# Diagonal score blocks computed once and decayed on GpSimd; the attention result stored transposed with its sums

### What does this kernel compute?

```python
# x: 8 x 1024 x 256; 16 heads of 16; sa, ca, ga, sb, cb, gb from silu(c) @ wmod
h = _layernorm(x) * (1 + ca) + sa
q, k, v = h @ W_q, h @ W_k, h @ W_v
latent_kv = (k + v) @ W_down_kv                      # 64 wide
k_rec, v_rec = latent_kv @ W_up_k, latent_kv @ W_up_v
scores = einsum('bhqd,bhkd->bhqk', q, k_rec) / sqrt(256)
scores = scores * exp(-0.01 * abs(t[:, None] - t[None, :]))   # decay by distance, on the score
attn = softmax(scores)                               # 8 x 16 heads x 1024 x 1024
x = x + ga * ((attn @ v_rec) @ W_o)
h = _layernorm(x) * (1 + cb) + sb
gate, y = fp4_linear(h, w_gate), fp4_linear(h, w_up) # FF = 704; inputs and weights rounded to FP4 by blocks of 16
x = x + gb * fp4_linear(silu(gate) * y, w_down)
```

### Which lines change?

The diagonal block is computed once, in the "low" version without the maxima rows, for four heads into side_ps one step ahead. ScalarE copies it to SBUF, GpSimd multiplies it by a 128x128 table of decay and subtracts the row maxima, and ScalarE writes its exponential straight into the probabilities. The maxima are for this stored to DRAM and read back broadcast to 128 partitions, 1 MB for each half of a unit. The two diagonal matmuls of each scores tile go, as do the VectorE limits and the GpSimd additions, and the exponential leaves out a diagonal block at the first or last place of the half. The transposes of the result, the reciprocals and the divisions leave the attention stage; the result and its sums are stored transposed by SyncE's queue. The feed setup inverts all sums at once (128x1024), and the feed loads the result and the inverses, multiplies them on GpSimd and projects without transposing.

```diff
+    diag = sb("diag", [P, 2, UH, P], F32)
+    shift = sb("shift", [P, 2, UH, HALF], F32)
...
+            if unit > 0:
+                sp.wait_ge(shift_loaded[1], 16 * unit)
+            sp.dma_start(t["max_whole"], max_whole[:]).then_inc(max_stored, 16)
+
+        def load_shift(unit, hf):
+            sp.wait_ge(max_stored, 16 * (unit + 1))
+            if unit > 0:
+                sp.wait_ge(diag_shifted, 2 * DIAG * (unit - 1) + DIAG * (hf + 1))
+            sp.dma_start(shift[:, hf], t["max_whole"].rearrange("(h c) q -> h (c q)", c=TILES)[
+                :, hf * HALF:(hf + 1) * HALF].unsqueeze(0).broadcast_to([P, UH, HALF])).then_inc(shift_loaded[hf], 16)
...
+        def store_out(unit, hf):
+            b, u, n = unit // UNITS, unit % UNITS, 2 * unit + hf
+            queries = slice(hf * HALF, (hf + 1) * HALF)
+            sp.wait_ge(out_copied, n + 1)
+            for h in range(UH):
+                sp.dma_start(t["attn_t"][b, u * UH + h, :, queries],
+                             out_t[h * VW:h * VW + HD, n % OUTS, :]).then_inc(out_stored[n % OUTS], 16)
+            sp.dma_start(t["sums"][b, u * UH:(u + 1) * UH, queries],
+                         out_t[HD:P:VW, n % OUTS, :]).then_inc(out_stored[n % OUTS], 16)
+
+        def step(unit):
+            nonlast = unit < UNITS * B - 1
+            if unit > 0:
 
                 sp.wait_ge(exp_done, SCORE_TILES * unit)
-            if not (last and u >= UNITS - 2):
-                load_low(b if u < 2 else b + 1, (u + 2) % UNITS)
-            if not (last and u == UNITS - 1):
-                load_up(b if u < UNITS - 1 else b + 1, (u + 1) % UNITS)
-                load_max_rows(unit + 1, (u + 1) % UNITS)
+                sp.wait_ge(diag_copied, 2 * DIAG * unit)
+                load_shift(unit, 1)
+            if nonlast:
+                load_up((unit + 1) // UNITS, (unit + 1) % UNITS)
+                if unit > 0:
+                    sp.wait_ge(pv_done, STEPS * unit)
+                load_v((unit + 1) // UNITS, (unit + 1) % UNITS)
+            if unit > 0:
+                store_out(unit - 1, 1)
+            store_out(unit, 0)
+            if nonlast:
+                load_max_rows(unit + 1, (unit + 1) % UNITS)
+                load_shift(unit + 1, 0)
+            if unit + 3 < UNITS * B:
+                load_low((unit + 3) // UNITS, (unit + 3) % UNITS)
...
-        def add_diagonal(b, u, g):
-
-            unit, at = UNITS * b + u, g % DIAG * P
-            count = held(pool, diagonals_before(unit, g + 1))
-            pool.wait_ge(minus_ones_set, UNITS + 2)
-            pool.wait_ge(up_exp_done, count)
-            nc.gpsimd.tensor_tensor(probs[:, g % PROBS, :, at:at + P], probs[:, g % PROBS, :, at:at + P],
-                                    up_probs[:, g % 2], ALU.add).then_inc(diag_added, 1)
-
-        def store(b, u, hf):
-            n = 2 * (UNITS * b + u) + hf
-            pool.wait_ge(out_ready, n + 1)
-            pool.dma_start(t["attn"][b, hf * HALF:(hf + 1) * HALF, u * UH * HD:(u + 1) * UH * HD].rearrange(
-                "(c p) n -> p c n", p=P), out_n[:].rearrange("p c h d -> p c (h d)")).then_inc(out_stored, 16)
-
-        def unit_steps(b, u, first):
+        pool.wait_ge(const_loaded, 16)
+        pool.wait_ge(minus_ones_set, UNITS + 2)
+
+        def decay_diagonal(unit, g):
+            n = diagonals_before(unit, g)
+            pool.wait_ge(diag_copied, n + 1)
+            if n > 0:
+                pool.wait_ge(diag_shifted, n)
+            nc.gpsimd.tensor_tensor(diag[:, g % 2], diag[:, g % 2], diag_decay[:].unsqueeze(1).broadcast_to([P, UH, P]),
+                                    ALU.mult).then_inc(diag_decayed, 1)
+
+        def shift_diagonal(unit, g):
+            n, hf, at = diagonals_before(unit, g), g // TILES, g % DIAG * P
+            pool.wait_ge(diag_decayed, n + 1)
+            pool.wait_ge(shift_loaded[hf], 16 * (unit + 1))
+            nc.gpsimd.tensor_tensor(diag[:, g % 2], diag[:, g % 2], shift[:, hf, :, at:at + P],
+                                    ALU.subtract).then_inc(diag_shifted, 1)
...
-            pe.transpose(turned_max,
-                         max_parts[:].rearrange("p t n -> p (t n)"), ident_bf[:]).then_inc(max_turn_ready, 1)
+            if unit > 0:
+                pe.wait_ge(diag_copied, 2 * DIAG * unit - DIAG)
+            pe.transpose(turned_max, max_parts[:].rearrange("p t n -> p (t n)"), ident_bf[:])
+            pe.transpose(turned_whole, row_max[:, unit % 2], w["ident"][:]).then_inc(max_turn_ready, 1)
...
             if is_diagonal(g):
-                at = score_ps[:, i % 2, turn - q0:turn - q0 + P]
-                pe.matmul(at, low[1][u][:, h, ks], low[0][u][:, h, ks], start=True, stop=False)
-                mm = pe.matmul(at, ident_bf[:], unserved[:], start=False, stop=True)
                 turn += P
...
-        def up_diagonals(b, u, g):
+        def diagonals(b, u, g):
 
             unit, kb = UNITS * b + u, g % TILES
             ks = slice(kb * P, (kb + 1) * P)
-            if g == TILES + DIAG:
-                pe.wait_ge(out_ready, 2 * unit + 1)
-            pe.wait_ge(up_limited, diagonals_before(unit, g))
+            if g == 0 and unit == 0 or g == TILES + DIAG and unit < UNITS * B - 1:
+                pe.wait_ge(max_turn_copied, 2 * (unit + 1 + (g > 0)))
+            pe.wait_ge(diag_copied, diagonals_before(unit, g))
             for h in range(UH):
-                mm = pe.matmul(side_ps[:, h, :], up[1][u % 2][:, h, ks], up[0][u % 2][:, h, ks],
+                mm = pe.matmul(side_ps[:, h, :], low[1][u][0:KROWS, h, ks], low[0][u][0:KROWS, h, ks],
                                start=True, stop=True)
-            mm.then_inc(up_ready, 1)
+            mm.then_inc(diag_ready, 1)
...
-        def turn_out(n, turned_maxima=0):
-
-            if not (isinstance(turned_maxima, int) and turned_maxima == 0):
-                pe.wait_ge(max_turn_copied, turned_maxima)
-            pe.wait_ge(out_copied, n + 1)
-            pe.wait_ge(out_ready, n)
-            pe.wait_ge(up_limited, DIAG * (n + 1))
-            for c in range(DIAG):
-                mm = pe.transpose(side_ps[:, c, :], out_t[:, c * P:(c + 1) * P], w["ident"][:])
-            mm.then_inc(out_turned, 1)
...
+                    if h == 1 and is_diagonal((g + 1) % STEPS) and not (last and g == STEPS - 1):
+                        diagonals(*steps_on(b, u, g))
...
+        def copy_out(unit, hf):
+            n = 2 * unit + hf
             act.wait_ge(pv_done, TILES * (n + 1))
-            act.wait_ge(out_turned, n)
-            nc.scalar.activation(out_t[:], pv_ps[:], ACT.Copy).then_inc(out_copied, 1)
+            if n >= OUTS:
+                act.wait_ge(out_stored[n % OUTS], 16 * OUT_STORES * (n // OUTS))
+            nc.scalar.activation(out_t[:, n % OUTS, :], pv_ps[:], ACT.Copy).then_inc(out_copied, 1)
...
+            first = P if is_diagonal(g) and g % DIAG == 0 else 0
+            end = HALF - P if is_diagonal(g) and g % DIAG == DIAG - 1 else HALF
             act.wait_ge(scores_ready, SCORE_TILES * unit + i + 1)
-            nc.scalar.activation(probs[:, g % PROBS, h, :], score_ps[:, i % 2, :], ACT.Exp).then_inc(exp_done, 1)
-
-        def up_exps(b, u, g):
-            act.wait_ge(up_limited, diagonals_before(UNITS * b + u, g + 1))
-            nc.scalar.activation(up_probs[:, g % 2], up_probs[:, g % 2], ACT.Exp).then_inc(up_exp_done, 1)
+            nc.scalar.activation(probs[:, g % PROBS, h, first:end], score_ps[:, i % 2, first:end],
+                                 ACT.Exp).then_inc(exp_done, 1)
+
+        def copy_diagonal(b, u, g):
+            n = diagonals_before(UNITS * b + u, g)
+            act.wait_ge(diag_ready, n + 1)
+            if n >= 2:
+                act.wait_ge(diag_exp_done, n - 1)
+            nc.scalar.activation(diag[:, g % 2], side_ps[:], ACT.Copy).then_inc(diag_copied, 1)
+
+        def diagonal_exp(b, u, g):
+            unit, at = UNITS * b + u, g % DIAG * P
+            act.wait_ge(exp_done, SCORE_TILES * unit + UH * (g + 1))
+            act.wait_ge(diag_shifted, diagonals_before(unit, g + 1))
+            nc.scalar.activation(probs[:, g % PROBS, :, at:at + P], diag[:, g % 2], ACT.Exp).then_inc(diag_exp_done, 1)
 
         def unit_steps(b, u, first):
             unit = UNITS * b + u
+            last = unit == UNITS * B - 1
             for g in range(STEPS):
                 if not (first and g < PROBS):
                     act.wait_ge(pv_done, STEPS * unit + g - PROBS + 1)
                 for h in range(UH):
                     exp(unit, g, h)
-                    if h == UP_EXP and not (first and g == 0) and is_diagonal((g - 1) % STEPS):
-                        up_exps(*steps_back(b, u, g, 1))
+                    if h == DIAG_EXP and not (first and g == 0) and is_diagonal((g - 1) % STEPS):
+                        diagonal_exp(*steps_back(b, u, g, 1))
+                if is_diagonal((g + 1) % STEPS) and not (last and g == STEPS - 1):
```

(122 more changed lines are left out.)

127 lines of the change are left out of this document (59 added, 68 removed).

### Where does the old version spend its time?

One profiled execution on the slowest core, in us unless ns is written; L12 is line 12 of the kernel. 1 busy time (PEld: TensorE's weight loads), 2 busy tenths in 40 slices (PEclk: granted clock), 3 DMA queues, 4 the chain that ended last, 5 costly groups with the idle time before them and its releaser, 6 DMA issues. The chain is left out here.

```text
span 2751.1 us, 44454 instructions
## 1 busy us (share of the span) xinstructions
PE 2592.5 (94%) x15110; PEld 1205.3 (44%) x15110; DVE 2308.7 (84%) x4659; ACT 1600.6 (58%) x2988; POOL 971.2 (35%) x865
## 2 busy tenths in 40 slices
PE   5787669999999999999999999999977999999998
PEld 3333304344344344344344344343323566666665
DVE  5988788888888888888888888888755888888886
ACT  3666507777777777777777777777762222222221
POOL 3666532222122122122122122122131565556664
PEclk9667659999999999999999999999996999999999
DMA  4778864546546536446446446456201111111110
GB/s 153 239 243 257 264 127 82 85 62 91 82 62 92 81 66 95 74 69 96 72 71 95 70 74 95 69 74 92 47 7 39 37 44 42 41 41 43 41 34 18
DMA packets 207074, 238.20 MB, mean 87 GB/s; under 512 B 32256, under 2 KB 150784, under 8 KB 206720
## 3 DMA queue, kind: packets, MB, share of 16 engines
q1 hardware_dynamic: 194560, 218.56, 41.2%
q0 software_dynamic: 3072, 8.39, 1.2%
q10 hardware_dynamic: 9216, 8.39, 0.9%
HBM read 149.79 MB, written 83.89 MB: 85 GB/s over the span
## 5 line engine op out<-in xcount | busy, mean ns | idle before, releaser
L856 DVE CUSTOM_DVE_ANT_0 unread<-max_ps,toeplitz_sb 128x1024 bf16<-128x1024 f32 x1024 | 1218.5, 1218 | 212.9 <-PE max_ps L689 207.6
L817 ACT ACTIVATE probs<-score_ps 128x512 f32<-128x512 f32 x2048 | 1111.5, 598 | 431.0 <-PE score_ps L722 287.3
L689 PE MATMUL max_ps<-k_low,q_low 96*128 96x512 bf16 x2048 | 712.9, 391 | 27.5 <-DVE ident_bf L847 17.9
L651 POOL TENSOR_TENSOR probs<-probs,up_probs 128x512 f32<-128x512 f32 x256 | 336.3, 1314 | 610.0 <-ACT up_probs L821 610.0
L750 PE MATMUL pv_ps<-probs,v 128*32 128x512 f32 x4096 | 545.5, 605 | 3.3 <-POOL probs L651 3.3
L714 PE MATMUL score_ps<-q_up,k_up 99*128 99x512 bf16 (+3 forms) x1280 | 408.6, 320 | 5.3 <-ACT probs L817 4.5
L722 PE MATMUL score_ps<-q_low,k_low 99*128 99x512 bf16 (+3 forms) x1280 | 406.2, 318 | 5.2 <-ACT probs L817 4.5
L1284 PE MATMUL gu_ps<-wgu_t,turned 128*128 128x512 f32 (+1 forms) x768 | 314.4, 559 | 0.6 <-DVE hid L1445 0.6
L657 POOL DMA_DIRECT2D attn<-out_n x64 | 48.8, 763 | 694.8 <-DVE out_n L920 671.4
L714 PEld LDWEIGHTS score_ps<-q_up,k_up 99*128 99x128 bf16 x1280 | 123.8, 97 | 357.3 <-ACT probs L817 340.8
L689 PEld LDWEIGHTS max_ps<-k_low,q_low 96*128 96x128 bf16 x2048 | 193.3, 99 | 146.0 <-DVE row_max L856 68.3
(11 more groups left out here) (145 smaller groups left out, 3186.3 us busy)
## 6 DMA issues: line engine op xcount, KB each, us to landing
splits<-parts SPq DMA_DIRECT2D x128, 384.0 KB, 2.7
q_low<-splits SPq DMA_DIRECT2D x192, 128.0 KB, 4.4
k_low<-splits SPq DMA_DIRECT2D x192, 128.0 KB, 7.2
q_up<-splits SPq DMA_DIRECT2D x192, 128.0 KB, 9.8
k_up<-splits SPq DMA_DIRECT2D x192, 128.0 KB, 12.7
v_padded<-v_out SPq DMA_DIRECT2D x64, 256.0 KB, 3.7
v<-v_padded SPq DMA_DIRECT2D x32, 512.0 KB, 14.8
x_in<-in_L_attn_x SPq DMA_DIRECT2D x16, 512.0 KB, 5.3
```

Of the source, the lines that this page charges most:

```text
L651: nc.gpsimd.tensor_tensor(probs[:, g % PROBS, :, at:at + P], probs[:, g % PROBS, :, at:at + P], up_probs[:, g % 2], ALU.add).then_inc(diag ...
L689: mm = pe.matmul(max_ps[:, i % 2, half * HALF:(half + 1) * HALF], low[0][u][0:KROWS, h, qb * P:(qb + 1) * P], low[1][u][0:KROWS, h, half * ...
L817: nc.scalar.activation(probs[:, g % PROBS, h, :], score_ps[:, i % 2, :], ACT.Exp).then_inc(exp_done, 1)
L856: nc.vector.tensor_tensor_reduce(unread[:, i % 2, :], max_ps[:, i % 2, :], toeplitz[:, at:at + S], 1.0, -3.0e38, ALU.mult, ALU.max, row_ma ...
```

### How fast was the old version?

| what | value |
|---|---|
| median time | 2756.39 us |
| profiled execution, its own time and its span | 2753.01 us, 2751.1 us |
| busy: TensorE matmul, VectorE, ScalarE, GpSimd | 94%, 84%, 58%, 35% |
| 700 to 2020 us (attention): matmul, VectorE, ScalarE, GpSimd busy | 1313.8, 1133.0, 1006.0, 309.9 of 1320 us |
| the same stretch: granted clock, share of the DMA engines, rate | 1.00, 0.51, 76 GB/s |
| 2130 to 2751 us (feed): matmul, VectorE, ScalarE, GpSimd busy | 609.0, 538.1, 138.8, 360.0 of 621 us |
| the same stretch: granted clock, share of the DMA engines | 0.99, 0.12 |
| ScalarE exponential of the second diagonal copies (up_probs), 128x512 | 633 ns each |
| VectorE reduction of a row of maxima, 128x1024 | 1218 ns each |

### What was predicted before the run?

Attention was taken as bound by TensorE or its loop with ScalarE, the feed by TensorE. 2756 - 93 (attention) - 17 (feed) + 4 (setup) gave about 2650 us; predicted 2655 us, range 2605 to 2730.

### Did it help?

Change in run time: -2.8%.

The changed kernel takes 2677.68 us (median) against 2754.07 us for the kernel before in the same comparison: ratio 0.9722, 95% interval 0.9696 to 0.9749, faster by 76 us. One of the four executions of the kernel before took 3293.43 us; without it that kernel's median is 2751.76 us and the gain 74 us. The gain is the difference of two larger numbers: attention is 116 us shorter, the feed-forward 39 us longer.

A forecast was written before the change was run, and what follows sets the result against it.

The forecast's parts named there:

- Diagonal steps: Attention: with two matmuls fewer per scores tile, diagonal steps fall from 3.33 to 3.0 us on average, saving 85 us.
- the step with the output copy: Attention: the diagonal step that also copies the output gets 3.5 us, which gives back 16 us.
- ScalarE was said to become tight: Attention, diagonal steps: six ScalarE instructions, one started every 0.5 us, fill 3.0 us, less where the exponential is shortened.
- The transposes of the result in attention: Attention: two groups per unit leave TensorE, about 0.45 us each, 29 us, less 5 us for transposing the maxima.
- Attention as a whole: Attention stage: diagonal steps and transposes together make it about 93 us shorter.
- GpSimd in attention: Attention: two GpSimd operations in place of one, 2 x 1304 ns, fit into 3.0 us with little room.
- the strongest way to end slower: Attention loads: if broadcasts cost twice their bytes, 54 us a unit, units wait and the total nears 2830 us.
- The step that failed: the feed: Feed: TensorE, busy 609 of 621 us, loses two transposes, 0.27 us per tile; 64 tiles give 17 us.
- Setup: Feed setup: inverting the sums may cost 5 us, the lost tail of attention gives some back; counted as +4.

### Why was the prediction right in its total and wrong in the feed?

**The main cause.** The kernel got faster, from 2754.07 to 2677.68 us, because attention was bound by TensorE in its diagonal steps and the change took two 128-column matmuls off it in each scores tile that holds a diagonal block. With these matmuls alone put back into the changed kernel, attention took 89 us more and diagonal steps went from 2.86 to 3.32 us. With the four transposes of the result alone put back, twice per unit, it took 29 us more. Together that is 118 us, where attention got 116 us shorter, and attention with the same code differed by up to 4 us between runs. The feed gave 39 us back. By an estimate from the trace, taking VectorE's limits away (the minimum with a limit on each second diagonal copy) was needed too for the last part: before, VectorE idled only 0.35 us in a diagonal step, less than the 0.46 us that the step lost. What the matmuls would have given with the limits kept was not run.

**Diagonal steps: the mechanism right, the size too small.** The prediction put them at 3.0 us on average and the gain at 85 us less 16 us for the step with the output copy, 69 us in all; it was 89 us. ScalarE was said to become tight, and it did: in a full diagonal step it starts six instructions without a gap. But six starts take 2.9 us (1026.23 to 1029.14), not 3.0, and four of the eight steps have shortened exponentials. The prediction also expected them to fall only to about a plain step, 2.95 us; they went below it. TensorE got rid of eight matmuls of 0.058 us, 0.46 us in all, and the step lost 0.46 where 0.33 was counted. The step with the copy of the result came as said, 3.43 us against 3.5.

**The transposes of the result in attention.** Forecast at 29 us for 64 groups of 0.45 us; with them put back, 28.9 us, with the same spread of 4 us. Attention as a whole was forecast at 93 us less and came to 116.

**GpSimd in attention.** Said to fit with little room: it did. It has two instructions of 1.30 us in each diagonal step of 2.86 us, and ScalarE waited for it 7.6 us in 1240 us. As the strongest way to end slower the prediction named the broadcasts of the maxima; the DMA engines' share went from 0.51 to 0.56, where the estimate by bytes was near 0.8, and 1 MB landed in 7.7 us.

**The step that failed: the feed.** The prediction said that TensorE is busy in 609 of 621 us of the feed, so that two transposes less per tile give 17 us. The feed got 39 us longer (in two other runs the same feed took 684.0 and 684.2 us, which is 36 us longer). A nearly full engine was taken for the only bound. VectorE had 8.5 us of work in a tile of 9.6 us, and the multiplication that the change puts on GpSimd was counted as free because GpSimd had room. It was not priced by what it does to VectorE. In the trace after, two tensor_scalars of VectorE begin while a GpSimd instruction runs and end 0.15 us after it ends: the first on `h_buf`, a step of the rounding to FP4, takes 0.82 us for 0.28 beside the new multiplication, and `normed`, the normalisation, 1.42 us for 0.40 beside an older instruction of GpSimd. That is 1.54 us per tile against 1.1 us of slack, and the tile goes from 9.61 to 10.06 us. With the multiplication left out the feed took 649.2 us, as before the change (648.3 us), and the kernel 2642.74 us. With the multiplication kept and the transposes put back on TensorE the feed took 685.5 us against 687.4: TensorE was no longer the bound. Even without the multiplication the missing transposes gave 0.07 us per tile and not 0.27: TensorE then waited about 0.20 us a tile for GpSimd's product of the hidden tensor, which comes late, it seems, because `normed` meets GpSimd's instruction again (0.94 us). With the multiplication moved to VectorE the feed took 659.4 us, so 28 of the 38 us come back.

On this the Trainium skill, page "SBUF — State Buffer", section "Who interferes with whom", says that VectorE in a 2-port mode, which it says tensor_scalar can enter, and GpSimd take one shared port pair in turns, each for a whole instruction. The trace agrees: the longer instructions of VectorE end 0.15 us after GpSimd's, and with the multiplication gone the one on `h_buf` is back at 0.29 us. The same section says that a tensor_tensor with both inputs in SBUF contends with GpSimd's reads. Here the trace agrees too: the multiplication took 0.72 us where VectorE was idle at the start of the feed, 1.01 us beside one such instruction, and 1.64 us when it was held back to run beside several.

**Part of the feed's loss is in its filling.** From the memset to the first silu it was 26.3 us before, 35.0 us after, and 29.3 us with the multiplication left out: in four of the first tiles the projection waited 2.8 to 3.0 us each for the multiplication, which stands behind other work in GpSimd's order. The granted clock of this stretch was 0.71 before and 0.55 after; what the clock cost was not separated.

**Setup.** The inversion of 128x1024 sums took 6.53 us on VectorE, most of it while TensorE transposed weights; from attention to the feed it was 1 us more. Forecast were 4 us.

The sum of the prediction was 2650 us and its figure 2655. 23 us more gain in attention, 56 us in the feed (17 forecast as gain, 39 measured as loss), 2 us less elsewhere, and 2 us because the kernel before had 2754 us in the comparison and not 2756, give 2650 - 23 + 56 - 2 - 2 = 2679 us; measured were 2677.68. That the range held the result was in part luck: two errors of opposite sign partly cancelled.

### What carries over to other kernels?

A busy share of 98% names an engine that is full, not the only one that is: before work is moved off it, look at how much slack the next engine has per iteration (1.1 us of 9.6 here), for that bounds what can be gained or lost unseen. It is only a bound: 0.27 us taken off TensorE gave 0.07 us here. Price an instruction put on GpSimd by the VectorE instructions it will overlap, tensor_scalar above all, and not by GpSimd's idle share; the smallest test is to leave it out and to look whether the others' durations change. In a stage bound by TensorE, matmuls issued without a gap are worth their distance in the timeline: 0.45 us per group of transposes was forecast and measured.

### What did the runs show of the hardware that was not expected?

Whether a VectorE instruction pays for GpSimd's is a matter of phase: `normed` took 0.40 us in the kernel before, 0.94 us with 0.27 us less on TensorE per tile, and 1.42 us once VectorE set the pace, with the same instruction and the same neighbour on GpSimd. ScalarE starts exponentials of 128x512 every 0.48 us in a run although each takes 0.60 us alone (0.5 us was forecast). A reciprocal of 128x1024 took 6.53 us on VectorE, while one of 128x16 took 0.23 us.
